# Normalization of four short layers: deviation applied at the eviction, row sums moved into an earlier loop, zero products in the gaps

## The diff under test

In four layers (L0 cross-attention, L0 feed-forward, L3 self-attention, L3 feed-forward) x minus mean is turned and multiplied without the factor rstd = (var + eps)^-0.5, and rstd multiplies the product where VectorE takes it out of PSUM. In layer 3 the row sums of all eight groups are made inside the cross-attention's loop, between its queries and its normalization of the heads, and kept; their loads and that of the v weights are issued in that loop. Products of zeros (128 x 128 by 128 x 128) are issued on TensorE before and after the turns of L3's two layers, and at the start 10 instead of 5, without waiting for the constants.

```diff
@@ -211,6 +211,26 @@
         v.wait_ge(*ph.done("ln_rstd"))
         v.tensor_scalar(k.xn, k.x, k.mv[:, 0:1], k.rstd, ALU.subtract, ALU.mult).then_inc(ph.mark("ln_xn"), 1)
 
+    def ln_dve_late(self, v, ph):
+
+        k = self.k
+        k.link(v.bn_stats(k.stats, k.x))
+        k.link(v.bn_aggr(k.mv, k.stats))
+        v.tensor_scalar(k.xn, k.x, k.mv[:, 0:1], None, ALU.subtract).then_inc(ph.mark("ln_xn"), 1)
+        v.tensor_scalar(k.var, k.mv[:, 1:2], 1e-5, None, ALU.add).then_inc(ph.mark("ln_var"), 1)
+        v.wait_ge(*ph.done("ln_rstd"))
+
+    def add_scaled_output(self, v, ph):
+
+        k = self.k
+        v.scalar_tensor_tensor(out=k.x, in0=k.ps(7), scalar=k.rstd, in1=k.x, op0=ALU.mult, op1=ALU.add).then_inc(ph.drain("y"), 1)
+        v.wait_ge(*ph.drained("y"))
+
+    def warm(self, pe, bank, n):
+
+        for _ in range(n):
+            pe.matmul(self.k.ps(bank)[:, 0:P], self.k.zeros, self.k.zeros, start=True, stop=True)
+
     def add_output(self, v, ph):
 
         k = self.k
...
-
     def pe(self, pe):
         k, p = self.k, self.p
+        pe.wait_ge(*p.room("s"))
+        self.warm(pe, 0, 10)
+        pe.wait_ge(k.sem("load_const"), 16)
+        self.ln_pe(pe, p)
+        self.warm(pe, 0, 4)
         pe.wait_ge(*p.room("q"))
-        self.warm(pe, 5)
-        self.ln_pe(pe, p)
-        self.warm(pe, 2)
         pe.wait_ge(*p.drained("ln"))
         pe.wait_ge(*p.loaded("load_wq"))
         self.project(pe, k.ps(5), self.wq, D).then_inc(p.fill("q"), 1)
@@ -404,10 +421,10 @@
 
     def dve(self, v):
         k, p = self.k, self.p
-        self.ln_dve(v, p)
+        self.ln_dve_late(v, p)
         v.wait_ge(*p.loaded("load_bias"))
         v.wait_ge(*p.filled("q"))
-        v.tensor_tensor(self.q, k.ps(5), self.bq, ALU.add).then_inc(p.drain("q"), 1)
+        v.scalar_tensor_tensor(out=self.q, in0=k.ps(5), scalar=k.rstd, in1=self.bq, op0=ALU.mult, op1=ALU.add).then_inc(p.drain("q"), 1)
         v.wait_ge(*p.drained("q"))
...
@@ -2043,6 +2060,8 @@
         else:
             turned = [(f"kT{b}", str(self.TURN_BANK[b])) for b in self.BLOCKS] + [("qT", "6")]
         attend = [("o0", "2"), ("o1", "3"), ("oT", "4"), ("load_wo", "load_wo")]
+        if not self.rope:
+            attend += [("load_rows", "load_rows"), ("pair", "row_pairs"), ("row_sum", "row_sums")]
...
@@ -2096,6 +2115,8 @@
         sp.wait_ge(*f.done("ones"))
         self.ahead.stored(sp)
         self.load(sp, "v", 0).then_inc(b.mark("load_v"), 16)
+        if not self.rope:
+            k.layers["L3a"].load_rows(sp, 0).then_inc(b.mark("load_rows"), 16)
 
         sp.wait_ge(*f.filled("k3"))
@@ -2116,6 +2137,11 @@
             else:
                 sp.wait_ge(*b.filled("o1", g))
                 self.load(sp, "v", g + 1).then_inc(b.mark("load_v"), 16)
+            if not self.rope:
+                sp.wait_ge(*b.done("pair", g))
+                k.layers["L3a"].load_rows(sp, g + 1).then_inc(b.mark("load_rows"), 16)
+                if g == 0:
+                    k.layers["L3a"].load_early(sp)
             sp.wait_ge(*b.done("part", g))
             self.load(sp, "wo", g + 1).then_inc(b.mark("load_wo"), 16)
...
@@ -2481,6 +2507,8 @@
                 self.dve_keys_var(v, b, 3, g)
                 keys(3)
             self.dve_queries(v, b, g)
+            if not self.rope:
+                k.layers["L3a"].dve_rows(v, b, g, g)
             self.dve_attend(v, b, g)
         k.chain.end(GROUPS - 1)
         if not self.rope and "L3f" in k.layers:
@@ -2488,6 +2516,8 @@
         self.dve_scores(v, self.last)
         self.dve_max(v, self.last)
         self.dve_shifts(v, self.last)
+        if not self.rope:
+            k.layers["L3a"].dve_rows(v, self.last, 0, GROUPS - 1)
         self.dve_attend(v, self.last)
         v.wait_ge(*self.last.filled("y"))
...
@@ -2773,38 +2803,34 @@
 
 
 
-    SLOTS = 4
-
     def __init__(self, k):
         super().__init__(k)
-        ev = [("load_v", "load_values")] + [(f"load{g}", f"load_expert{g % self.SLOTS}") for g in range(GROUPS)]
-        ev += [(f"pair{g}", "row_pairs") for g in range(GROUPS)] + [(f"sum{g}", "row_sums") for g in range(GROUPS)]
-        self.y = self.p = Phase(k, ev + LN_EVENTS + [("v0", "5"), ("v1", "6"), ("part0", "l3a_part"), ("part1", "l3a_part"), ("part2", "l3a_part"), ("part3", "l3a_part"),
-                                     ("part4", "l3a_part"), ("part5", "l3a_part"), ("part6", "l3a_part"), ("y", "7")])
-        w, p0, a = k.area("weights"), k.area("pack0"), k.area("work")
-        self.wv = w[:, 5120:9216].rearrange("p (o n) -> p o n", o=DC)
-        self.slots = [w[:, 9216:11264], w[:, 11264:13312], p0[:, 0:2048], p0[:, 2048:4096]]
-        self.pairs = [a[:, 1024 * j:1024 * j + 1024] for j in range(2)]
-        self.sums = [a[:, 2048 + 512 * j:2560 + 512 * j] for j in range(4)]
-        self.vT = a[:, 4096:5120]
+        self.y = self.p = Phase(k, [("load_v", "load_values")] + LN_EVENTS + [("v0", "5"), ("v1", "6"), ("y", "7")])
+        self.wv = k.area("weights", 5120, 9216).rearrange("p (o n) -> p o n", o=DC)
+        self.rows, self.pair = k.area("weights", 9216, 11264), k.area("weights", 11264, 12288)
+        self.sums = k.area("pack0", 0, 4096)
+        self.vT = k.area("work", 4096, 5120)
+
+    def load_early(self, sp):
+        sp.dma_start(self.k.area("weights", 5120, 9216), self.k.dram["l3a_v"]).then_inc(self.p.mark("load_v"), 16)
 
     def load_rows(self, sp, g):
-        sp.dma_start(self.slots[g % self.SLOTS], self.k.dram["l3a_out"][g]).then_inc(self.p.mark(f"load{g}"), 16)
-
-    def sp(self, sp):
-        k, p = self.k, self.p
-        if "L2f" in k.layers:
-            sp.wait_ge(*k.layers["L2f"].y.drained("y"))
-        sp.dma_start(k.area("weights", 5120, 9216), k.dram["l3a_v"]).then_inc(p.mark("load_v"), 16)
-        for g in range(self.SLOTS):
-            self.load_rows(sp, g)
-        for g in range(self.SLOTS, GROUPS):
-            sp.wait_ge(*p.done(f"pair{g - self.SLOTS}"))
-            self.load_rows(sp, g)
+        return sp.dma_start(self.rows, self.k.dram["l3a_out"][g])
+
+    def dve_rows(self, v, ph, g, group):
+
+        v.wait_ge(*ph.loaded("load_rows", g))
+        v.tensor_tensor(self.pair, self.rows[:, 0:1024], self.rows[:, 1024:2048], ALU.add).then_inc(ph.mark("pair"), 1)
+        v.wait_ge(*ph.done("pair", g))
+        out = self.sums[:, bass.ds(group * 512, 512)] if not isinstance(group, int) else self.sums[:, group * 512:(group + 1) * 512]
+        v.tensor_tensor(out, self.pair[:, 0:512], self.pair[:, 512:1024], ALU.add).then_inc(ph.mark("row_sum"), 1)
 
     def pe(self, pe):
         k, p = self.k, self.p
+        pe.wait_ge(*p.room("v0"))
+        self.warm(pe, 5, 9)
         self.ln_pe(pe, p)
+        self.warm(pe, 5, 2)
         pe.wait_ge(*p.drained("ln"))
         pe.wait_ge(*p.loaded("load_v"))
         for j in range(2):
@@ -2814,13 +2840,13 @@
                 for o in range(DC):
                     last = pe.matmul(k.ps(5 + j)[:, c * P:(c + 1) * P], self.wv[:, o, g * P:(g + 1) * P], k.xnT[:, o, :], start=o == 0, stop=o == DC - 1)
             last.then_inc(p.fill(f"v{j}"), 1)
+        pe.wait_ge(*k.layers["L3x"].last.done("row_sum"))
         pe.wait_ge(*p.room("y"))
         for g in range(GROUPS):
             if g % 4 == 0:
                 pe.wait_ge(*p.drained(f"v{g // 4}"))
-            pe.wait_ge(*p.done(f"sum{g}"))
-            ins = pe.matmul(k.ps(7), self.vT[:, g * P:(g + 1) * P], self.sums[g % 4], start=g == 0, stop=g == GROUPS - 1)
-            ins.then_inc(p.mark(f"part{g}") if g < GROUPS - 1 else p.fill("y"), 1)
+            last = pe.matmul(k.ps(7), self.vT[:, g * P:(g + 1) * P], self.sums[:, g * 512:(g + 1) * 512], start=g == 0, stop=g == GROUPS - 1)
+        last.then_inc(p.fill("y"), 1)
 
     def act(self, act):
         k, p = self.k, self.p
@@ -2831,18 +2857,9 @@
 
     def dve(self, v):
         k, p = self.k, self.p
-        self.ln_dve(v, p)
-        for g in range(GROUPS):
-            slot, pair = self.slots[g % self.SLOTS], self.pairs[g % 2]
-            v.wait_ge(*p.loaded(f"load{g}"))
-            v.tensor_tensor(pair, slot[:, 0:1024], slot[:, 1024:2048], ALU.add).then_inc(p.mark(f"pair{g}"), 1)
-            v.wait_ge(*p.done(f"pair{g}"))
-            if g >= 4:
-
-                v.wait_ge(*p.done(f"part{g - 4}"))
-            v.tensor_tensor(self.sums[g % 4], pair[:, 0:512], pair[:, 512:1024], ALU.add).then_inc(p.mark(f"sum{g}"), 1)
+        self.ln_dve_late(v, p)
         v.wait_ge(*p.filled("y"))
-        self.add_output(v, p)
+        self.add_scaled_output(v, p)
 
 
 
@@ -2895,7 +2912,10 @@
 
     def pe(self, pe):
         k, p = self.k, self.p
+        pe.wait_ge(*p.room("e"))
+        self.warm(pe, 5, 9)
         self.ln_pe(pe, p)
+        self.warm(pe, 5, 2)
         pe.wait_ge(*p.drained("ln"))
         pe.wait_ge(*p.room("e"))
@@ -2974,7 +2994,6 @@
 
         @block.tensor
         def _(pe):
-            pe.wait_ge(*start.loaded("load_const"))
```

(8 more changed lines are left out.)

## The computation

```python
def _layernorm(x, axis=-1, eps=1e-05):
    m = jnp.mean(x, axis=axis, keepdims=True)
    v = jnp.var(x, axis=axis, keepdims=True)
    return (x - m) / jnp.sqrt(v + eps)
...
x = x + _L0_xattn_ref(_layernorm(x, axis=-1), ctx_4096, ...)   # q = n @ Wq + bq; attention over the context
x = x + _L0_attn_ref(...)
x = x + _L0_ffn_ref(_layernorm(x, axis=-1), ...)               # n @ W.T + bias + LoRA(n)
...                                                            # L1, L2: six layers; L3_xattn
x = x + _L3_attn_ref(_layernorm(x, axis=-1), ...)              # sequence of one token: out = v, repeated for 4 query heads
x = x + _L3_ffn_ref(_layernorm(x, axis=-1), ...)               # base(n) + 0.5 * fourier(decode(encode(n)))
```

## The kernel as it stood

| What | Value |
|---|---|
| median of 3 runs (lowest, highest) | 1746.66 us (1745.74, 1751.22) |
| profiled execution, its own time / its span | 1747.98 us / 1746.2 us |
| granted TensorE clock, mean of the span | 0.986 |
| TensorE busy, VectorE busy, ScalarE busy | 95%, 58%, 25% of the span |
| share of the chain that ended last: PE, DVE, ACT | 81%, 10%, 4% |
| four turns of the norm in L3 self-attention / in L3 feed-forward (L239) | 0.66 us / 1.11 us |
| one pair add / one row add on VectorE in L3 self-attention (L2838, L2843) | 1.22 us / 0.69 us |
| last y of L3 self-attention added (L217) / last y of L3 feed-forward added | at 1729.56 us / at 1743.05 us |
| scores begin in L0 cross-attention, which read the whole turned context (L246) | at 22.63 us |

### One profiled run, no edit

One profiled execution on the slowest core, in us unless ns is written; L12 is line 12 of the kernel. 1 busy time (PEld: TensorE's weight loads), 2 busy tenths in 40 slices (PEclk: granted clock), 3 DMA queues, 4 the chain that ended last, 5 costly groups with the idle time before them and its releaser, 6 DMA issues.

```text
span 1746.2 us, 20740 instructions
## 1 busy us (share of the span) xinstructions
PE 1664.3 (95%) x7744; PEld 1059.8 (61%) x7744; DVE 1017.8 (58%) x1661; ACT 435.4 (25%) x876; POOL 60.1 (3%) x75
## 2 busy tenths in 40 slices
PE   8999889999999999999999999899999999999996
PEld 4455444457676643665566556565667778677774
DVE  2234322258888637778777877443276666766654
ACT  1311111134343320222022202231122333223320
POOL 0000000000000000000000000000101011000100
PEclk9999999999999999999999999999999999999998
DMA  9155540056676461221122213160311221212033
GB/s 352 62 182 174 192 188 1 12 206 244 249 298 248 174 196 43 79 69 64 59 80 67 66 54 121 46 247 21 95 52 48 78 67 41 78 48 91 29 165 140
DMA packets 69491, 206.34 MB, mean 118 GB/s; under 512 B 4408, under 2 KB 52536, under 8 KB 53568
## 3 DMA queue, kind: packets, MB, share of 16 engines
q1 hardware_dynamic: 33472, 187.78, 29.9%
q10 hardware_dynamic: 35968, 17.83, 3.5%
HBM read 189.54 MB, written 16.06 MB: 118 GB/s over the span
## 4 chain that ended last, share of the span: by engine, by line
PE 81%; DVE 10%; ACT 4%; issue 4%; ACTq 1%; POOL 0%; DMA 0%; DVEq 0%; POOLq 0%; SPq 0%
PE bank L246 12%; PE wide L2138 12%; PE wide L246 10%; PE wide L2251 10%; PE bank L297 7%; PE wide L297 4%; PE wide L1138 4%; PE bank L1190 3%; PE bank L1751 3%; DVE mem L2442 3%; PE wide L2145 3%; PE bank L239 3%; ACT mem L2363 2%; PE bank L598 2%; PE bank L1170 1%
## 5 line engine op out<-in xcount | busy, mean ns | idle before, releaser
L246 PE MATMUL bank<-mem 128*128 128x128 f32 (+3 forms) x1192 | 311.8, 415 | 7.2 <-ACT mem L234 5.6
L246 PEld LDWEIGHTS bank<-mem 128*128 128x128 f32 x1192 | 175.6, 194 | 122.5 <-issue 112.5
L2251 PE MATMUL wide<-mem 128*128 128x129 f32 x2048 | 242.9, 276 | 6.9 <-ACT mem L2363 6.9
L2138 PE MATMUL wide<-mem 128*128 128x512 f32 x512 | 243.3, 600 | 4.3 <-issue 2.4
L2251 PEld LDWEIGHTS wide<-mem 128*128 128x128 f32 x2048 | 235.0, 192 | 19.4 <-ACT mem L2363 9.7
L2416 DVE TENSOR_TENSOR mem<-wide,mem 128x512 f32<-128x512 f32 x256 | 176.4, 692 | 113.1 <-PE wide L2138 110.4
L246 PE MATMUL wide<-mem 128*128 128x128 f32 (+2 forms) x864 | 205.3, 389 | 1.8 <-ACT mem L234 1.1
L246 PEld LDWEIGHTS wide<-mem 128*128 128x128 f32 x864 | 127.6, 192 | 78.8 <-issue 74.0
L2442 DVE TENSOR_TENSOR mem<-mem 128x2048 f32<-128x2048 f32 (+1 forms) x80 | 144.0, 1861 | 41.2 <-ACT mem L2357 41.2
L2138 PEld LDWEIGHTS wide<-mem 128*128 128x128 f32 x512 | 89.0, 190 | 108.7 <-issue 70.8
L297 PE MATMUL bank<-mem 128*128 128x512 f32 (+1 forms) x344 | 148.6, 578 | 4.0 <-issue 4.0
(11 more groups left out here) (300 smaller groups left out, 1557.1 us busy)
## 6 DMA issues: line engine op xcount, KB each, us to landing
mem<-in_l1a SPq DMA_DIRECT2D x16, 2048.0 KB, 7.3
mem<-in_l1a SPq DMA_DIRECT2D x8, 2560.0 KB, 8.5
mem<-in_l2x SPq DMA_DIRECT2D x16, 1024.0 KB, 5.1
mem<-in_l3x SPq DMA_DIRECT2D x16, 1024.0 KB, 5.0
mem<-in_l0a SPq DMA_DIRECT2D x8, 1536.0 KB, 6.4
mem<-in_l0a SPq DMA_DIRECT2D x8, 1024.0 KB, 4.9
l2x_values<-mem ACTq DMA_DIRECT2D x32, 256.0 KB, 2.3
mem<-scan_cs SPq DMA_DIRECT2D x8, 1024.0 KB, 6.8
```

The costliest lines, as they stand in the source:

```text
L246: last = pe.matmul(out[:, 0:n], src[:, o, :], w[:, o, :], start=start and o == 0, stop=stop and o == DC - 1)
L2138: pe.matmul(self.k.ps(t % 2), self.keysT[:, t * P:(t + 1) * P], self.qT, start=True, stop=True).then_inc(ph.fill(f"s{t}"), 1)
L2251: last = pe.matmul(k.ps(2 + h // 2)[:, h % 2 * (P + 1):(h % 2 + 1) * (P + 1)], self.probsT[:, c:c + P], self.values[:, t, :], start=t == 0 ...
```

## Forecast, written ahead of the run

TensorE was taken to bound the kernel nearly everywhere, but the four layers touched to be short chains across engines. 4.1 + 3.7 + 0.2 + 1.3 - 0.5 = 8.8 us off 1746.7 gave 1737.9 us, range 1733.5 to 1742.

## Measured

Faster: a run takes 0.66% less time than it did.

In the same comparison the changed kernel took 1736.68 us (median of 4 runs, 1735.75 to 1738.23) and the kernel before 1748.33 us (4 runs): a ratio of 0.9934, 95% interval 0.9914 to 0.9954, so 11.65 us faster. In a later comparison with more runs the ratio was 0.9942 [0.9920, 0.9964], with medians of 1740.13 and 1749.76 us.

A forecast was written before the change was run, and what follows sets the result against it.

The forecast's parts named there:

- Norm off the chain: Layer 3's self-attention and feed-forward: turning before the deviation is known takes a 0.67 us wait and 0.15 us step away, 0.8 us.
- Zero products keep the clock up: Layer 3: self-attention's 64 product entries fall from 8.87 to 7.1 us, 1.7 saved; feed-forward's 16 from 6.90 to about 4.4.
- the faster turns of the feed-forward: Layer 3's feed-forward: turns at the higher clock level gain 0.45 us, part of that layer's 3.7 us.
- Row sums ready: Layer 3's self-attention: the last 16 entries follow at once at 0.43 us, ending near 1725.4 us instead of 1729.5.
- Adds in layer 3's loop: Layer 3's loop: adds of 1.22 + 0.69 us per turn fit barely into VectorE's idle 2.17 us; 0.5 us charged in all.
- Layer 0's cross-attention: Start: 0.8 us of norm and 1 us on the first product, together 1.9, counted as 1.3 for the context load.
- Layer 0's feed-forward: Layer 0: a context unit already fills TensorE during this layer's norm, so only 0.2 us gained.
- layer 3's two layers: Layer 3's self-attention and feed-forward: gains of 4.1 us and 3.7 us.

## Looking back

### Why the prediction was right, and which of its terms were not

**The main cause.** The gain is that of layer 3's self-attention and feed-forward. They took 21.8 and 15.2 us before and 18.0 and 11.6 us after, 7.4 us less, the same to 0.1 us in three traces with the change; with layer 3 alone changed the kernel stood at 0.9951 [0.9934, 0.9969] of the time before, with the whole change at 0.9942 [0.9920, 0.9964]. By the steps of the traces some 1.6 us of it are the norm, 1.5 us the row sums that were ready, and the rest, some 4.2 us, faster products and turns at the higher clock. The forecast took 8.8 us off 1746.7, to 1737.9 us; measured were 11.65 us off (1748.33 to 1736.68) first, and 9.6 us off (1749.76 to 1740.13) with more runs.

**Norm off the chain (forecast 0.8 us a layer): right.** From the variance to the first turn the layers took 1.64 us before (1709.24 to 1710.88) and 0.77 after (1704.71 to 1705.48), 0.87 us each: the 0.15 us step (which stands ahead of the 0.67 us wait for GpSimd, not behind it as the forecast has it) and the power on GpSimd now run beside the turns. The factor at the eviction costs 0.75 us instead of 0.69.

**Zero products keep the clock up (forecast 1.7 us in the self-attention, 2.5 and 0.45 in the feed-forward): right in kind, some 0.2 us too much each in the first two.** Before, the granted clock was 0.92 and 0.77 in the two layers, after it 1.00; the 64 entries took 7.41 us instead of 8.87, the feed-forward's entries 4.59 instead of 6.90. Without the zero products the clock was 0.91 and 0.87 again and the two layers took 33.0 us instead of 29.6. So 3.4 us hang on products that compute nothing. The last term, the faster turns of the feed-forward, did not need them: without them the turns took 0.65 us too, against 1.11 before. That the row sums were ready did not keep the clock up in the products behind.

**Row sums ready (forecast 1.6 us, the rest of the self-attention's 4.1): right, and worth more than its own term.** The last 16 entries took 7.03 us (1714.07 to 1721.10) instead of 8.6 (1720.93 to 1729.51), 1.5 us less. But with the sums put back into the layer, and everything else kept, it took 22.75 us, 4.7 more than with the whole change and 1.0 more than before. The terms do not add: with VectorE's adds behind the norm, the earlier norm and the faster product only lead to a longer wait, and then to one for the weight rows (0.64 and 1.53 us). The sums moved away are what lets the other two count. What was moved is the adds and the loads of their rows together: in the kernel before the last rows landed only 0.6 us ahead of their add, so adds made faster in place would soon have met the loads. No run tells the two apart.

**Adds in layer 3's loop (charged 0.5 us): nothing.** VectorE stood idle for 2.17 us there; the adds left 0.18 to 0.19 us of it in all seven turns, and a turn took 54.66 us before and after. That layer was 1.6 us longer all the same, ahead of its first turn's end, at a granted clock of 0.98 instead of 1.00; it was as long with layer 0 alone changed, where it holds no adds (471.72 us against 471.62).

**Layer 0's cross-attention (forecast 1.3 us): this step failed.** It named the load of the context as a limit and still counted 1.3 of 1.9 us, where the load left nothing to gain. Already in the kernel before the context landed at 22.5 us and the scores began 0.1 us behind it, at 22.63. With the change the second product came 2.1 us earlier, and the scores 0.2 us, by as much as the context happened to land earlier; over eight traces of either code it landed at 21.9 to 22.7 us. What the forecast leaves out is that the time saved ahead of the scores comes back as one wait of 2.3 to 2.6 us, where 0.8 stood before. In five traces with this part the layer took 55.3, 55.7, 57.0, 57.8 and 58.4 us, the last three with a granted clock that fell to 0.97, 0.94 and 0.94; in three without it the layer took 55.6 to 55.7 us at 1.00. With layer 0 alone changed the time was 1.0005 [0.9990, 1.0020] of before. Layer 0's feed-forward (forecast 0.2 us) was 13.5 and 13.6 us: the norm there lies behind a product of another layer, and gave nothing.

**Why the first comparison showed more than the forecast.** The two last layers and layer 0's cross-attention gave 7.6 us between the first two traces. Another 4.3 us came from the layers between them: those that the change leaves alone were 5.9 us shorter together, layer 3's cross-attention 1.6 us longer. The changed kernel's own sum over these layers was 1643.4 us in one trace and 1647.9 in the next. The lengths differ by steps of about 1.7 us, as L1's feed-forward of 16.7 or 18.4 us does, at a granted clock of 1.00 or 0.91. Of the 5.9 us, 4.8 lie in layer 0's self-attention and L1's cross-attention (162.7 to 159.5 us and 115.0 to 113.3), and these took the short lengths also with layer 3 alone changed, where all code ahead of them is as before, and the long ones with the whole change but for layer 3's zero products.

So the measured gain was above the forecast's 8.8 us although the parts that it named gave only 7.6. Layer 0's cross-attention was 1.1 us too high, layer 3's two layers 0.4 and layer 0's feed-forward 0.2, and the charge of 0.5 us for the adds offsets a part of that. As far as the traces show, the rest is where the clock fell in those runs. That 1736.68 us came so near to 1737.9 is therefore in part luck; with more runs the changed kernel stood at 1740.13 us. Open is whether a part of these 4.3 us is the change's on average: the ratios of layer 3 alone and of the whole change, 0.9951 and 0.9942, can't be told apart.

### What to carry to other kernels

When a short chain of engines bounds a layer, look for the engine that would bound it next, and take that work out first: the earlier norm and the faster product were worth 2.3 us in the self-attention only because the row sums were gone; with the sums put back the layer took 22.75 us, against 21.77 before any change. A stage that starts earlier gains no more than the next load allows; read the landing of that load before counting. Compare stage by stage in two traces of the same program before a difference in an untouched stage is given to a change: here two traces of the changed kernel differed by 4.5 us in such stages.

### What the hardware showed that was not expected

The same instructions after the same idle time ran at either clock level. In two executions of the changed kernel TensorE waited 2.63 and 2.61 us for the context, and the 32 score entries behind took 13.97 and 15.67 us, at a granted clock of 1.00 and 0.97 over the layer; with layer 0 alone changed it waited 2.35 us, and they took 16.84, at 0.94. The Trainium skill, "TensorE: Matmul & The Clock Gate", section "Part 1: The HAM clock gate", says that the monitor behind the clock runs freely, is not reset by a kernel's start, and so gives one kernel different numbers of slow matmuls from run to run. These traces agree: 13.97 us against 15.67 for one program. They add that the same holds in the middle of a kernel: in two traces of the kernel before, the second layer of L1 took 266.10 and 264.29 us and the first of L2 498.60 and 500.29. Its 40 runs of the later comparisons lay between 1743.98 us at a mean granted clock of 0.989 and 1754.18 us at 0.984, a spread of 10 us, as large as the gain measured.

Zero products kept the clock up at no cost that shows: 18 entries took 2.17 us in the time between a layer's last product and the turns, which still waited 0.25 us for VectorE behind them. In the three traces with them and with the row sums ready the granted clock of the two layers was 0.99 to 1.00. They did not keep it up where TensorE stood waiting ahead of them: with the row sums put back it waited 2.35 us for the last sum, and the two layers had 0.92 and 0.93.
